# Products without a reader in seven waits of TensorE, in a two-layer decoder on one core

## The chip, the cores and the metric

The kernel runs on one core of a Trainium2 chip. The metric is the time of one execution on the device in microseconds (us); the number for a kernel is the median over its runs.

## What is computed

The reference is a decoder of two layers over x of 8 batches x 256 tokens x 256 features, float32, with a context of 8 x 77 x 256. Each layer adds three things to x, each worked out from a layer norm of x:

```python
x = x + L0_attn(ln(x), W_qkv, W_proj, b_proj)        # 16 heads of 16, a band of 64 keys to each side
x = x + L0_xattn(ln(x), ctx, ctx, wq, bq, ...)       # 16 heads of 16 over 77 context rows
x = x + L0_ffn(ln(x), Wg, W1, W2, W3)                # 8 experts, top 2, silu(h1) * h2, hidden 682
x = x + L1_attn(ln(x), gamma, beta, Wq, Wk, Wv, Wo)  # 16 heads of 64, all keys
x = x + L1_xattn(ctx, ctx, ln(x), Wv, Wk, Wq, Wo, bo)
x = x + L1_ffn(ln(x), Wr, W1, b1, W2, b2)            # 8 experts, top 2, gelu, hidden 1024
```

## The kernel before

The six parts run one after the other, each as a block of five instruction streams (TensorE, VectorE, ScalarE, GpSimd and the SyncE queue) with a barrier between blocks. In the names of the profile they are L0a, L0x, L0f, L1a, L1x and L1f. Tokens lie on the 128 partitions, two tiles to a batch.

**Self-attentions.** `attention_banded` (L0a) and `attention_quads` (L1a) go through the batches in units of heads. TensorE's program makes the first batch's things (`FIRST`: the turned rows x, then k and q, or q0 and k0), then the first scores, and then goes round the units. `make(0, "x")` waits for `xn_done`: VectorE takes the statistics of batch 0, GpSimd the reciprocal root, VectorE the normalised rows. TensorE turns them with the identity, ScalarE copies them out, and only then come the products with the weights. In L0a TensorE first waits for the weights and for `cleared` and `built` (VectorE's last step of `built` is L815); in L1a it waits for the weights, which are long there. `ps_o` is a bank that only the values write, each time with a start flag.

**Cross-attentions.** `attention_crossed` (L0x, L1x) goes through 16 units, two to a batch. The whole order of TensorE is written out in one list, `turns`; every entry takes the next of seven banks (`bank`), and before a bank is written its last user, seven entries ahead, must be done (`wait_free`). `START`, `MID` and `END` say which side jobs go with a unit: r0 turns the normalised rows of a batch for the router, r1 makes the router's logits, r2 counts with two small products the places of the chosen tokens, o is the output projection. After the last unit comes its `values`, then `TAIL`: r0, r1, o, r2 of what is left of batches 6 and 7. The router's part goes round the engines: after o, VectorE adds to x and takes statistics, GpSimd the root, ScalarE writes normalised rows (`route_norm`, L383, which also waits until the scatters of two batches before have landed, since they read the same buffer), TensorE r0, ScalarE copies, TensorE r1, ScalarE copies, VectorE picks the experts (`choose`), TensorE r2, ScalarE copies, VectorE works out slots (`slots`), GpSimd scatters the rows to the expert table with four indirect DMAs for a batch (`send`, L513). On VectorE `values` is followed by `sums` (the reciprocal, L256, and the output, L259); in the tail its order is sums(15), slots(5), choose(6), add(7), slots(6), choose(7), slots(7), then the list of blocks. On GpSimd it is send(5), route_norm(7), send(6), send(7), and a wait for the landings.

**Experts.** `moe` (L0f gated, L1f plain) loops over the blocks of 128 rows that the list names. TensorE turns the rows of block 0 (`turn_rows(0)`, L1678, which waits for `rows_landed`, the DMA of the rows, and `rows_ready`, an increment of ScalarE), then enters the loops over experts and blocks: it loads the expert's numbers into registers, waits for the weights and for ScalarE's copy of the turned rows, and makes the up products (L1686), turns the next rows, and makes the down products (L1695) into `ps_y`.

All products are float32. The lines that the change and the prediction touch: L61 to L88 the lists of `attention_crossed`, L166 `wait_out`, L177 `wait_free`, the TensorE streams of L0a and L1a ahead of `FIRST`, and that of `moe` ahead of `turn_rows(0)`.

Of the kernel before, what the change touches and what calls it, by code (L numbers as in the profile page):

```python
# [6 lines left out]
P = 128  # L7
# [8 lines left out]
B, S, D = 8, 256, 256  # L16
# [20 lines left out]
    return (n + 1) * per_block + j + 1  # L37


def attention_crossed(nc, name, env, q_scale, wq, wk, wv, wo, bq, bk, bv, bo, w_landed, route, other_loads):  # L40


# [4 lines left out]
    X, ident, neg_half, eps = env["X"], env["ident"], env["neg_half"], env["eps"]  # L47
# [3 lines left out]
    DH, GROUPS, CHUNKS, HALVES = 16, 4, 2, 2  # L51
    BANKS = 7
    PITCH = 144
    units = B * CHUNKS
# [6 lines left out]
    START = [[], [(-2, "r1")]]  # L61
    MID = [[(1, "q"), (-2, "r0")], [(1, "v"), (-1, "o"), (2, "x")]]
    END = [[], [(-2, "r2")]]
    KEYS_AT = {1: [("k", 0, 1)], 2: [("k", 1, 1)], 7: [("k", 0, 2)], 8: [("k", 1, 2)]}
    FIRST = [("c", g) for g in range(3) if turn_ctx] + [("b", 0)] * (bv is not None) + [("k", 0, 0), ("k", 1, 0), ("v", 0), ("x", 0), ("q", 0)]
    REST = [("x", 1)]
    TAIL = [("r0", B - 2), ("r1", B - 2), ("o", B - 1), ("r2", B - 2), ("r0", B - 1), ("r1", B - 1), ("r2", B - 1)]

    def part(u):
        return u // CHUNKS, u % CHUNKS  # L70
# [1 line left out]
    def of(table, u):  # L72
        b, c = part(u)
        return [(e, b + n) for n, e in table[c] if 0 <= b + n < B]

    def mid(u):
        return of(MID, u) + KEYS_AT.get(u, [])


    def four(kind, u):  # L80
        return [(kind, u, r) for r in range(GROUPS)]

    turns = FIRST + four("s", 0) + REST
    for u in range(units):
        turns += of(START, u) + (four("s", u + 1) if u + 1 < units else []) + [("m", u)] + mid(u) + four("p", u) + of(END, u)
    turns += TAIL
    at = {t: i for i, t in enumerate(turns)}
    events = [t for t in turns if t[0] not in "smpo"]  # L88
    by_scalar = [t for t in events if t[0] != "b"]
    keys_made = [t for t in events if t[0] == "k"]  # L90

# [18 lines left out]
    with ExitStack() as stack:  # L110
# [10 lines left out]
        ps_o = stack.enter_context(nc.psum_tensor(f"{name}_ps_o", [P, 512], F32))  # L121
# [43 lines left out]

        def wait_out(eng, *t):  # L166

            if t[0] == "o":
                eng.wait_ge(added, t[1] + 1)
            elif t[0] == "b":  # L170
                eng.wait_ge(bias_out, 1)
            else:
                if t[0] == "k":
                    eng.wait_ge(out_keys, keys_made.index(t) + 1)
                eng.wait_ge(out_scalar, by_scalar.index(t) + 1)

        def wait_free(eng, *turn):  # L177

            if at[turn] < BANKS:
                return  # L180
            t = turns[at[turn] - BANKS]
            if t[0] == "s":
                eng.wait_ge(max_done, maxima[t[1], t[2]])
            elif t[0] == "m":
                eng.wait_ge(shifted, t[1] + 1)
            elif t[0] == "p":
                eng.wait_ge(exp_done, t[1] * GROUPS + t[2] + 1)
            else:
                wait_out(eng, *t)
# [12 lines left out]
        with nc.Block() as block:  # L202
# [164 lines left out]
            def _(eng):  # L367
# [17 lines left out]
                    ins.then_inc(xr_done, 1)  # L385

                def take(t):
                    if t[0] in "bo":
                        return
                    src = bank(*t)  # L390
                    eng.wait_ge(made, events.index(t) + 1)
# [1 line left out]
                    w = QT_N * EXPERTS  # L393
                    if t[0] == "c":
                        b0, b1, n = batches_of(t)
                        ins = eng.activation(ct[:, :, b0:b1, :], src[:, 0:DT * n * SC].rearrange("p (t b k) -> p t b k", t=DT, k=SC), ACT.Copy)
                    elif t[0] == "k":
                        b0, b1, n = batches_of(t)
# [146 lines left out]
            def _(eng):  # L545
# [5 lines left out]
                def make(t):  # L551
                    out = bank(*t)
                    wait_free(eng, *t)
                    if t[0] == "c":
                        b0, b1, n = batches_of(t)
                        for d in range(DT):
# [47 lines left out]
                    else:  # L604
                        eng.wait_ge(both_done, t[1] + 1)
                        w = QT_N * EXPERTS
# [60 lines left out]
                for u in range(units):  # L667
                    c = u % CHUNKS
                    for t in of(START, u):
                        make(t)  # L670
                    if u + 1 < units:
                        scores(u + 1)
                    turn_tops(u)
                    for t in mid(u):
                        make(t)
                    if c == 0 and u:
                        values(u - 1)
                    turned_scores(u)
                    if c == 1:
                        values(u - 1)  # L680
                    for t in of(END, u):
                        make(t)
                values(units - 1)
                for t in TAIL:
# [6 lines left out]
def attention_banded(nc, name, env, q_scale, wq, wk, wv, wo, bo, x_landed, w_landed, other_loads):  # L691
# [37 lines left out]
    with ExitStack() as stack:  # L729
# [65 lines left out]
        with nc.Block() as block:  # L795
# [186 lines left out]
            def _(eng):  # L982
# [64 lines left out]
                def values(u):  # L1047
# [12 lines left out]
                                                 stop=(v == 1 and t == KT - 1), skip_group_check=True)  # L1060
                    ins.then_inc(values_done, 1)

                for e in FIRST:
                    make(0, e)
                scores(0)
# [18 lines left out]
def attention_quads(nc, name, env, wq, wk, wv, wo, affine, q_scale, w_landed, x_back):  # L1084
# [29 lines left out]
    with ExitStack() as stack:  # L1114
# [51 lines left out]
        with nc.Block() as block:  # L1166
# [177 lines left out]
            def _(eng):  # L1344
# [73 lines left out]
                def projection(b, q):  # L1418
# [4 lines left out]
                    if q == QT_N - 1:  # L1423
                        ins.then_inc(projected, 1)

                for e in FIRST:
                    make(0, e)
                scores(0, 0)
# [113 lines left out]
def moe(nc, name, env, gated, weights, listed, route=None, afterwards=None):  # L1542
# [23 lines left out]
    with ExitStack() as inner:  # L1566
# [50 lines left out]
        with nc.Block() as block:  # L1617
# [52 lines left out]
            def _(eng):  # L1670
# [3 lines left out]
                def turn_rows(n):  # L1674
                    eng.wait_ge(rows_landed, (n + 1) * 16)
                    eng.wait_ge(rows_ready, count(1, n - 1, 0))
                    for c in range(DT):
                        ins = eng.transpose(ps_x[:, c * P:(c + 1) * P], rows[:, c * P:(c + 1) * P], ident[:, :])  # L1678
                    ins.then_inc(rows_turned, 1)
# [10 lines left out]
                def down(n, par, c):  # L1690
# [6 lines left out]
                    if c == CHUNKS - 1:  # L1697
                        ins.then_inc(down_done, 1)

                turn_rows(0)  # L1700
                if gated:
                    eng.wait_ge(cleared, 1)
# [366 lines left out]
```

## Time and profile before

| | |
|---|---|
| median of 3 runs | 1619.08 us (1619.07 to 1624.09) |
| profiled execution, its own time | 1630.61 us |
| its span, first to last instruction | 1628.9 us |
| TensorE products busy | 1460.9 us, 90% |
| TensorE weight loads busy | 1175.9 us, 72% |
| VectorE, ScalarE, GpSimd busy | 737.9, 618.7, 488.3 us |
| mean granted clock of TensorE | 0.949 |

The profile is of one execution, and its times are counted from its first instruction. The profiler's execution is longer than the timed runs. PE is TensorE's products, PEld its weight loads (which run beside products), DVE VectorE, ACT ScalarE, POOL GpSimd. A product's end is modelled, so neighbouring products overlap by some 0.07 to 0.2 us in the rows. The granted clock is 1.00 for 2.4 GHz and 0.50 for 1.2 GHz. Ahead of the first record of the clock the column shows 1.00 whatever the level.

### The profile page before, as it was taken

How to read it: one execution, taken by the hardware profiler on the slowest of the kernel's cores; microseconds unless marked ns; L12 is line 12 of the kernel's file. 1: busy time of each engine (PE TensorE's matmuls, PEld its weight loads, DVE VectorE, ACT ScalarE, POOL GpSimd, SP SyncE). 2: the span in 40 equal slices, each digit the busy share in tenths (PEclk: the TensorE clock that was granted, in tenths of full speed). 3: DMA queues.
4: the chain of work that ended last, by engine and by line, in shares of the span. 5: the costliest groups of instructions: out<-in, count | busy, mean ns of one | idle time of the engine just before them, and what ended most of it. 6: DMA issues, size and time to landing. Idle time of an engine off the chain costs nothing. (4 is left out here: it accounts for less than half of the span.)

```text
span 1628.9 us, 34750 instructions
## 1 busy us (share of the span) xinstructions
PE 1460.9 (90%) x11818; PEld 1175.9 (72%) x11819; DVE 737.9 (45%) x2088; ACT 618.7 (38%) x1716; POOL 488.3 (30%) x755
## 2 busy tenths in 40 slices
PE   4999978996599999969999999998799948999997
PEld 3666645664599999956777777776566638999997
DVE  4566645886233333324444444444278742222222
ACT  2333326652122222214455444544266413333342
POOL 2444441344222222222322323223124431222222
PEclk9999999997799999989999999999799858999999
DMA  9900002011133342330000000000301111443331
GB/s 313 330 19 2 2 7 109 31 54 59 34 87 86 85 132 43 84 73 1 1 1 1 1 0 2 1 1 0 110 14 41 54 53 34 134 98 88 92 86 30
DMA packets 79929, 97.60 MB, mean 60 GB/s; under 512 B 10539, under 2 KB 72851, under 8 KB 79827
## 3 DMA queue, kind: packets, MB, share of 16 engines
q1 hardware_dynamic: 64915, 77.85, 15.0%
q0 software_dynamic: 13680, 17.19, 6.1%
q8 instruction: 67, 1.10, 0.3%
q10 hardware_dynamic: 1232, 1.18, 0.2%
q14 instruction: 35, 0.29, 0.1%
HBM read 57.78 MB, written 39.59 MB: 60 GB/s over the span
## 5 line engine op out<-in xcount | busy, mean ns | idle before, releaser
L1329 POOL TENSOR_TENSOR L1a_prob<-L1a_prob,L1a_rtot 128x1024 f32<-128x1024 f32 x64 | 121.1, 1893 | 284.5 <-DVE L1a_rtot L1209 284.5
L1686 PEld LDWEIGHTS L0f_ps_h<-L0f_rows_t,L0f_w_up 128*128 128x128 f32 x1584 | 184.3, 194 | 11.7 <-issue 10.3
L1686 PE MATMUL L0f_ps_h<-L0f_rows_t,L0f_w_up 128*128 128x128 f32 x1584 | 185.9, 278 | 7.1 <-issue 7.1
L1747 ACT ACTIVATE L1f_hid<-L1f_ps_h,L1f_b_up 128x128 f32<-128x128 f32 x296 | 92.4, 363 | 166.3 <-PE L1f_ps_h L1686 166.3
L1686 PEld LDWEIGHTS L1f_ps_h<-L1f_rows_t,L1f_w_up 128*128 128x128 f32 x1184 | 139.4, 194 | 3.6 <-issue 1.8
L1686 PE MATMUL L1f_ps_h<-L1f_rows_t,L1f_w_up 128*128 128x128 f32 x1184 | 139.8, 277 | 1.4 <-ACT L1f_rows_t L1723 1.4
L1695 PE MATMUL L1f_ps_y<-L1f_w_down,L1f_hid 128*128 128x256 f32 x592 | 134.0, 379 | 0.3 <-ACT L1f_hid L1747 0.3
L1274 ACT ACTIVATE L1a_prob<-L1a_ps_s,L1a_nmax 128x256 f32<-128x256 f32 x256 | 118.2, 473 | 40.5 <-DVE L1a_nmax L1204 40.5
L1695 PEld LDWEIGHTS L1f_ps_y<-L1f_w_down,L1f_hid 128*128 128x128 f32 x592 | 109.6, 190 | 13.8 <-ACT L1f_hid L1747 0.5
L960 POOL TENSOR_SCALAR_AFFINE_SELECT L0a_prob<-L0a_prob 128x128 f32<-128x128 f32 (+1 forms) x256 | 78.8, 350 | 122.2 <-ACT L0a_prob L931 122.2
L1735 ACT ACTIVATE L0f_mid<-L0f_ps_h 128x256 f32<-128x256 f32 x72 | 27.6, 384 | 190.5 <-PE L0f_ps_h L1686 172.5
L1695 PE MATMUL L0f_ps_y<-L0f_w_down,L0f_hid 128*128 128x256 f32 x432 | 99.2, 379 | 0.0
L1204 DVE TENSOR_REDUCE L1a_nmax<-L1a_ps_s 128x2 f32<-128x512 f32 x128 | 79.4, 682 | 32.2 <-PE L1a_ps_s L1385 32.2
L1398 PEld LDWEIGHTS L1a_ps_t<-ident,L1a_prob 128*128 128x128 f32 x512 | 61.5, 142 | 40.6 <-issue 31.9
L1398 PE MATMUL L1a_ps_t<-ident,L1a_prob 128*128 128x128 f32 x512 | 80.3, 280 | 7.9 <-DVE L1a_prob_t L1213 5.5
L1695 PEld LDWEIGHTS L0f_ps_y<-L0f_w_down,L0f_hid 128*128 128x128 f32 x432 | 79.3, 190 | 9.3
L1797 DVE TENSOR_TENSOR L0f_hid<-L0f_mid,L0f_ps_h 128x256 f32<-128x256 f32 x72 | 30.3, 421 | 121.7 <-ACT L0f_mid L1735 86.9
L931 ACT ACTIVATE L0a_prob<-L0a_ps 128x384 f32<-128x384 f32 x128 | 52.4, 497 | 84.8 <-PE L0a_ps L1042 84.5
L1213 DVE COPY L1a_prob_t<-L1a_ps_t 128x512 f32<-128x512 f32 x64 | 43.6, 681 | 64.0 <-PE L1a_ps_t L1398 64.0
L1656 POOL TENSOR_TENSOR L0f_turn<-eps 128x1 f32<-128x1 f32 x37 | 7.0, 188 | 216.6 <-DVE L0f_y L1819 214.5
L1284 ACT ACTIVATE L1a_prob_t<-L1a_ps_t 128x512 f32<-128x512 f32 x64 | 38.3, 598 | 86.1 <-PE L1a_ps_t L1398 86.1
L1385 PE MATMUL L1a_ps_s<-L1a_k_t,L1a_q_t 64*128 64x256 f32 x512 | 67.5, 400 | 1.6 <-DVE L1a_k_t L1198 0.9
(337 smaller groups left out, 2778.8 us busy)
## 6 DMA issues: line engine op xcount, KB each, us to landing
expert_table<-zero SPq DMA_DIRECT2D x1, 16640.0 KB, 67.8
L0f_w_up<-in_w_dram SPq DMA_DIRECT2D x8, 1408.0 KB, 6.2
L1f_w_up<-in_w_dram SPq DMA_DIRECT2D x8, 1024.0 KB, 4.9
L1f_w_down<-in_w_dram SPq DMA_DIRECT2D x8, 1024.0 KB, 7.6
L0f_w_down<-in_w_dram SPq DMA_DIRECT2D x8, 768.0 KB, 8.2
L1f_rows<-expert_table SPq DMA_DIRECT2D x39, 130.0 KB, 2.3
L0f_rows<-expert_table SPq DMA_DIRECT2D x38, 130.0 KB
sums<-X SPq DMA_DIRECT2D x8, 256.0 KB, 2.1
```

The lines of the kernel that those rows point to most:

```text
L931: eng.activation(prob[u % 2][:, r, :, :], bank("p", u, r)[:, 0:KT * W].rearrange("p (t w) -> p t w", t=KT), ACT.Exp).then_inc(exp_done, 1)
L960: ins = eng.affine_select(out=p, in_=p, compare_op=ALU.is_ge, fill=0.0, base=base, pattern=[[0, 2], [sign, n]], channel_multiplier=-sign)
L1204: eng.tensor_reduce(nmax[:, j % RING, :], src, AX.X, ALU.max, negate=True).then_inc(max_done, 1)
L1213: eng.tensor_copy(prob_t[s % 2][:, k, :], ps_t[:, :]).then_inc(even_out, 1)
L1274: ins = eng.activation(prob[:, j % RING, q, :], ps_s[:, k, q * S:(q + 1) * S], ACT.Exp, bias=nmax[:, j % RING, q:q + 1], accum_out=total[: ...
L1284: eng.activation(prob_t[s % 2][:, k, :], ps_t[:, :], ACT.Copy).then_inc(odd_out, 1)
L1329: eng.tensor_tensor(v, v, r.unsqueeze(2).to_broadcast([P, 2 * QT_N, S]), ALU.mult).then_inc(norm_done, 1)
L1385: ins = eng.matmul(ps_s[:, 2 * pair + k, q * S:(q + 1) * S], q_t[b % 2][rows, 2 * s + pair, q * P:(q + 1) * P], k_t[b % 2][rows, 2 * s + p ...
L1398: ins = eng.transpose(ps_t[:, o:o + P], prob[:, j % RING, q, c * P:(c + 1) * P], ident[:, :])
L1686: ins = eng.matmul(ps_h[:, c, o:o + P], w_up[par][:, t, w0:w0 + P], rows_t[:, t, :], start=(t == 0), stop=(t == DT - 1))
L1695: ins = eng.matmul(ps_y[:, 0:D], hid[:, c, k * P:(k + 1) * P], w_down[par][:, 2 * c + k, :], start=(c == 0 and k == 0), stop=(c == CHUNKS ...
L1747: ins = eng.activation(hid[:, c, k * P:(k + 1) * P], ps_h[:, c, k * P:(k + 1) * P], ACT.Gelu, bias=b_up[par][:, 2 * c + k:2 * c + k + 1])
```

## The change

A helper writes n products of the identity by itself; nothing reads what they write. It is called at these places of TensorE's stream: in both cross-attentions ahead of the last unit's values (10), and in the tail ahead of r0 of batch 7 (16) and of r2 of batch 7 (5), as entries "w" of the list of turns; ahead of the first turned rows of L0a (14) and of L1a (8); ahead of the first turned rows of both expert stages (9). The entries take places in the ring of banks, and the other engines skip them.

```diff
+def idle_products(eng, out, ident, n):
+
+    for _ in range(n):
+        eng.matmul(out[:, 0:P], ident[:, :], ident[:, :], start=True, stop=True)
...
+    IDLE_AT = {B * CHUNKS - 1: [("w", 10)]}
...
-    TAIL = [("r0", B - 2), ("r1", B - 2), ("o", B - 1), ("r2", B - 2), ("r0", B - 1), ("r1", B - 1), ("r2", B - 1)]
+    TAIL = [("r0", B - 2), ("r1", B - 2), ("o", B - 1), ("r2", B - 2), ("w", 16), ("r0", B - 1), ("r1", B - 1), ("w", 5), ("r2", B - 1)]
...
-        turns += of(START, u) + (four("s", u + 1) if u + 1 < units else []) + [("m", u)] + mid(u) + four("p", u) + of(END, u)
+        turns += of(START, u) + (four("s", u + 1) if u + 1 < units else []) + [("m", u)] + mid(u) + four("p", u) + of(END, u) + IDLE_AT.get(u, [])
...
-    events = [t for t in turns if t[0] not in "smpo"]
+    events = [t for t in turns if t[0] not in "smpow"]
...
         def wait_out(eng, *t):
 
+            if t[0] == "w":
+                return
...
                 def take(t):
-                    if t[0] in "bo":
+                    if t[0] in "bow":
                         return
...
                     wait_free(eng, *t)
+                    if t[0] == "w":
+                        idle_products(eng, out, ident, t[1])
+                        return
...
-                    for t in of(END, u):
+                    for t in of(END, u) + IDLE_AT.get(u, []):
                         make(t)
...
+                idle_products(eng, ps_o, ident, 14)
                 for e in FIRST:
                     make(0, e)
                 scores(0)
...
+                idle_products(eng, ps_o, ident, 8)
                 for e in FIRST:
                     make(0, e)
                 scores(0, 0)
...
+                idle_products(eng, ps_y, ident, 9)
                 turn_rows(0)
```

## Rows read from the trace of the kernel before

**Rows 1.** The page, 40 slices: granted clock of TensorE in tenths.

```profile
PEclk9999999997799999989999999999799858999999
```

**Rows 2.** Stretches: us, busy time (count) by engine, PEclk, DMA share, GB/s.

```profile
379.68:383.10 3.42, 0.95 (x12) 0.52 (x4) 3.35 (x9) 1.60 (x5) 1.20 (x4) 1.00 0.22 77
383.10:430.88 47.78, 20.62 (x98) 16.52 (x99) 15.26 (x82) 6.37 (x15) 13.94 (x19) 0.50 0.14 48
717.60:734.67 17.07, 6.74 (x17) 5.26 (x18) 2.65 (x10) 2.83 (x4) 1.98 (x5) 0.50 0.41 126
1291.04:1304.69 13.65, 13.65 (x87) 8.24 (x85) 7.91 (x31) 2.82 (x6) 5.23 (x5) 0.50 0.11 40
1308.10:1352.48 44.38, 18.61 (x89) 14.51 (x90) 16.11 (x86) 6.12 (x16) 13.83 (x18) 0.50 0.15 52
```

**Rows 3.** A stretch of L0f's first block, L0f_ps_h alone, same columns.

```profile
425.70:430.88 5.18, 5.18 (x24) 5.18 (x25) 0.42 (x1) 0.38 (x1) 0.50 0.10 26
```

**Rows 4.** The chain that ended last, a piece of L1f.

```profile
1358.32 3.57 PE L1f_ps_h L1686 x32
```

**Rows 5.** Timeline, start of L0f: start, us, engine, line, operation, count.

```profile
419.50 1.28 ACT L1717 ACT_TABLE_LOAD   x1 [12.40 <-PEq L688]
...
423.35 0.69 PE L1678 MATMUL L0f_ps_x<-ident,L0f_rows 128*128 128x128 f32 x2 [16.57 <-DMA L0f_rows<-expert_table]
...
425.70 0.57 PE L1686 MATMUL L0f_ps_h<-L0f_rows_t,L0f_w_up 128*128 128x128 f32 x1 [1.67 <-issue]
```

**Rows 6.** Timeline, start of L1a.

```profile
723.80 0.75 DVE L1174 BATCH_NORM_STATS2 L1a_stats<-X 128x6 f32<-128x256 f32 x2 [9.50 <-PEq L1825]
...
726.83 1.09 PE L1360 MATMUL L1a_ps_f<-ident,L1a_xn 128*128 128x128 f32 x4 [13.13 <-DVE L1a_xn L1184]
...
729.02 3.78 PE L1371 MATMUL L1a_ps_f<-L1a_xt,wq 128*128 128x256 f32 x8 [1.11 <-ACT L1a_xt L1264]
...
732.60 2.92 PE L1371 MATMUL L1a_ps_f<-L1a_xt,wk 128*128 128x256 f32 x8
```

**Rows 7.** Timeline of PE, end of L1x and start of L1f.

```profile
1309.28 1.93 PE L658 MATMUL L1x_ps_o<-L1x_prob,L1x_v_s 77*32 77x256 f32 x16 [1.89 <-DVE L1x_o_t L259]
...
1325.00 1.09 PE L597 MATMUL L1x_ps<-ident,L1x_xr 128*128 128x128 f32 x4 [4.13 <-ACT L1x_xr L383]
...
1347.26 0.69 PE L1678 MATMUL L1f_ps_x<-ident,L1f_rows 128*128 128x128 f32 x2 [15.71 <-DMA L1f_rows<-expert_table]
1349.32 5.33 PE L1686 MATMUL L1f_ps_h<-L1f_rows_t,L1f_w_up 128*128 128x128 f32 x32 [1.37 <-ACT L1f_rows_t L1723]
```

**Rows 8.** Timeline of PE, end of L0x.

```profile
378.15 1.07 PE L658 MATMUL L0x_ps_o<-L0x_prob,L0x_v_s 77*32 77x256 f32 x16
...
383.83 1.93 PE L658 MATMUL L0x_ps_o<-L0x_prob,L0x_v_s 77*32 77x256 f32 x16 [3.19 <-DVE L0x_o_t L259]
...
400.23 1.09 PE L597 MATMUL L0x_ps<-ident,L0x_xr 128*128 128x128 f32 x4 [4.81 <-ACT L0x_xr L383]
402.10 1.85 PE L602 MATMUL L0x_ps<-wr,L0x_xr_t 128*128 128x8 f32 x8 [0.78 <-ACT L0x_xr_t L427]
405.77 0.58 PE L608 MATMUL L0x_ps<-L0x_both,before 128*128 128x16 f32 x2 [1.83 <-DVE L0x_both L295]
```

**Rows 9.** Timeline of DVE, end of L0x.

```profile
387.52 1.76 DVE L256 RECIPROCAL L0x_rsum<-L0x_ps_o 128x256 f32<-128x256 f32 x1 [3.84 <-PE L0x_ps_o L658]
```

**Rows 10.** Timeline of POOL, end of L0x.

```profile
395.49 0.96 POOL L513 DMA_INDIRECT expert_table<-L0x_xr,L0x_slot_i  x1 [0.30 <-issue]
```

**Rows 11.** Timeline of ACT, end of L0x.

```profile
399.00 1.09 ACT L383 ACTIVATE L0x_xr<-X,L0x_r_shift_by,L0x_r_rstd 128x256 f32<-128x256 f32 x2 [3.25 <-DMA expert_table<-L0x_xr,L0x_slot_i]
```

**Rows 12.** Timeline, start of L0a.

```profile
12.20 0.17 DVE L815 TENSOR_SCALAR L0a_scale<-L0a_mask 128x2 f32<-128x2 f32 x1
...
15.31 1.09 PE L995 MATMUL L0a_ps<-ident,L0a_xn 128*128 128x128 f32 x4 [15.31 <-DVE L0a_xn L831]
...
18.43 3.38 PE L1007 MATMUL L0a_ps<-L0a_xt,wk 128*128 128x256 f32 x8 [2.03 <-ACT L0a_xt L916]
```

## The prediction

> **What bounds the kernel now.** I read the 40 slices first: TensorE is the busiest engine and its granted clock is at full level in most slices, but dips in slices 10, 11, 18, 29 and 32 to 34 [rows 1]. Those are the joints between the stages. Then the table of stretches, cut where the clock changes: 47.78, 17.07, 13.65 and 44.38 us at 0.50, the lower of the two levels, 1.2 GHz against 2.4 [rows 2]. In the first of these TensorE is busy for only 20.62 us, so the most that a full clock could save there is about half of that, and only where TensorE's own work ends the wait of others. In the row just before it, at full clock, TensorE works 0.95 us of 3.42; then the clock falls. The change fills such holes with work, so that the clock stays up or is up sooner. So I price each hole: how long it is, what ends it, how long the products take in it at either level, and what of the work behind it gets shorter.
>
> **The price of a product.** A 128x128 float32 product is two instructions (L1686 has 16 calls and 32 instructions in one block). At half clock 24 instructions take 5.18 us [rows 3], so a product takes 0.43 us; at full clock 32 take 3.57 us [rows 4], so 0.223 us. That the products make the clock rise is not seen for these operands; for runs of ordinary products it is: work begins at 425.70, 729.02 and 1349.32 [rows 5 to 7], and the full clock comes at 430.88, 734.67 and 1352.48 [rows 2], 5.2, 5.65 and 3.2 us later. I take 3.2 to 5.7 us as the spread of that lag, 4.4 as its middle. Where it falls in one run is chance, so each term is a mean over it.
>
> **End of the first cross attention (L0x).** TensorE stands 3.19 us before the last unit's values, for a DVE result [rows 8]. Ten products at full clock take 2.23 us: hidden, and the fall at 383.1 should not come. The values then take what a unit's took at 378.15, 1.07 us for the first half and as much for the sums, 2.1 us [rows 8], not 3.64 (from 383.83 to shortly before 387.52, where DVE's reciprocal starts [rows 9]): 1.5 us gained. Is it on the path? Behind the values come reciprocal and slots on DVE, then POOL's four scatters, the last of which ends at 396.45 [rows 10], then ScalarE's copy at 399.00, which waited for the scatter's landing [rows 11], then the router's rows at 400.23 [rows 8]. The whole chain starts with the values, so it moves up by the 1.5 us. The output projection is shortened too, by nearly 2 us, but POOL is still scattering then: nothing more is gained by it. The 16 products stand in the hole of 4.81 us ahead of 400.23: 3.57 us at full clock, hidden; at half clock 6.9 us, 2.1 over. The last five stand in the hole of 1.83 us: 1.1 us or 2.2 us. At full clock all of the last three router steps would shrink, 1.09, 1.85 and about 1.0 us [rows 8] to a bit more than half, 1.7 us in all. But after the 16 products TensorE stands idle again for about 3 us, as long as the wait that let the clock fall above, so I count 0.5 of these 1.7 and 0.1 lost to the five. Sum: -1.9, ends -3.2 and +2.4 (nothing kept: 2.1 and 0.3 over). The new entries also take places in the ring of banks, so the rows of batch 6 now wait for batch 6 to be added; they need that sum anyway, so this costs nothing.
>
> **End of the second (L1x).** Same order, but the hole ahead of the values is 1.89 us and that ahead of the last rows 4.13 [rows 7]. Ten products at full clock are 0.35 over the first; 1.5 comes back in the values, and the later steps give 0.3, the five lose 0.1. In some phases this attention runs at half clock just before (1291.04 to 1304.69 [rows 2]); there the ten products take 4.3 us and lose more than they bring. I take -1.2; ends -2.9 and +3.45 (0.35, 2.8 and 0.3 over).
>
> **First rows of the experts.** TensorE leaves the barrier with the other engines (ScalarE at 419.50 [rows 5]) and has three semaphore steps, so nine products run from about 420.1 to 424.0 at half clock. The rows land at 423.35. Their turn comes 0.65 late, ScalarE's copy of it too; but TensorE's loop set-up holds the first product to 425.70 ("issue"), so this is hidden. With the lag counted from 420.1 the clock is up between 423.3 and 425.8, ahead of the work. Before, 5.18 us of work ran at half clock: 2.6 us to gain here, 2.2 at the mean lag. Since the wait of 1.67 us may let it fall again, -1.5; the end is -2.6. In L1f nine products run from about 1344.7 to 1348.6, and rows land at 1347.26: the turn is up to 1.3 late and the copy that released the first product [rows 7] some 0.4 late, unless the clock rises within the products. The first block shrinks from 5.33 to 3.57, 1.8. I take -1.2. No row shows how many instructions TensorE's sequencer can run ahead. If the 36 instructions stopped it, set-up would start after them and cost 0.65 and 1.3 us; those are the upper ends. By the nearest rows (the set-up runs while the turn is executed) I take none. The Trainium skill, page "TensorE: Matmul & The Clock Gate", table at its top, gives the engine a queue of 64; by that the sum is without this cost.
>
> **First tokens.** L1a: the barrier is left at 723.80, the rows come at 726.83 [rows 6]. Eight products at half clock end at 727.25, 0.4 late. The clock is up between 727 and 729.5, so the wq and wk products, 3.78 and 2.92 us [rows 6], take 1.89 each: up to 2.9 gained, more with the turn. DVE's copy of the keys, the scores and all other work of the stage stand behind them, so it counts. Mean over the lag, less the delay: -1.8; ends -3.3 and +0.4. L0a: TensorE is let go at about 12.4 by DVE's L815 and waits until 15.31 [rows 12]. Fourteen products take 6.0 us at half clock: the end lies between 17 and 18.45, so the first turn is 1.7 to 3.1 late. And behind it stand ScalarE's 2.03 us of table load and copy before wk. At full clock wk takes 1.89 and not 3.38, the turn 0.6 and not 1.09: 2.0 back. But the clock may fall in the 2.03 us. So this one loses: +0.6, ends -0.7 and +3.1.
>
> **Sum.** -1.9 -1.2 -1.5 -1.2 -1.8 +0.6 = -7.0 us. The profiled execution took 1630.61 us with a span of 1628.9, so 1623.6 for it; that time is 11.5 over the median of 1619.08, and I carry the difference over: 1612.1. A measurement here can tell about 0.3%, 4.9 us, from no change.
>
> **The rivals.** First: the clock rises in the products and falls again before the work. The starts of L0f, L1f and L1a then gain nothing; the tails and L0a's loss remain, -2.5, 1616.6. For it: waits of 1.1 to 2.0 us stand between products and work; against it: with the products ahead, TensorE is idle far less than at 379.68 to 383.10.
>
> Second, slower: the products of the identity by itself do not move the clock. Then all run as dead time at half clock: L0a +3.1, L0x 2.1 and 0.3, L1x 0.35, 2.8 and 0.3, L1a 0.4, L1f 0.4: +9.8, 1628.9. It decides in the 16 products: if they take 6.9 us and not 3.57, the tails lose. For it: the turns by identity at 15.31 and 726.83 each ran 1.09 us and no rise followed them directly; against it: these are too short to tell, and the products are ordinary ones. The Trainium skill, page "TensorE: Matmul & The Clock Gate", section "Part 4: PE-mode transpose", says that transposes by identity do not bring the clock to its upper level as other work does; if the products count as those do, this rival is the outcome. No row shows it for products that are not transposes.
>
> Third: all lags fall well and the tails keep the full clock: the lower ends sum to -14.5, 1604.6.
>
> **How the numbers follow.** Forecast 0.62, its own range 1606.5 to 1616; first rival 0.22; second 0.08; third 0.08. Below 1614.2 lie the third and some nine tenths of the forecast: 0.65. Above 1623.9 the second, 0.08. The rest, 0.27, is within 0.3%. The range leaves out the second rival and the edge of the third: 1604.5 to 1620.
>
> **What would show it.** In the profile after: products in the hole at 380.6 and no fall at 383; values at 2.1 us a unit; the 16 products in about 3.6 us; then the rows of batch 7 about 1.5 us sooner after the values' start as counted from 378; the low stretches shorter by the waits' ends; wq of L1a at 1.9 us; the first expert block at 5.07 and 3.57; the turn of L0a some 2 us later. Wrong would be: 0.43 us a product in the 16, a low stretch that begins where it did, or gains upstream that POOL's scatters swallow.

## The result, and the profile after

| | before | after |
|---|---|---|
| median | 1619.43 us (20 runs, 1612.85 to 1625.2) | 1612.51 us (20 runs, 1608.23 to 1615.02) |
| ratio of the times | | 0.9954, interval 0.9944 to 0.9965 |
| profiled execution, its own time | 1630.61 us | 1608.48 us |
| its span | 1628.9 us | 1606.8 us |
| mean granted clock | 0.949 | 0.971 |

The kernel is faster by 6.9 us; the forecast was 7.0. The two profiled executions differ by 22.1 us, so most of that is not the change: that of before is slower than all 20 timed runs, with low clock in places that the change does not touch (51.2 us at 0.50 outside the three joints below; after, 37.5). That of after lies under its median, so a profiled execution is not always the longer one. Stages must therefore be compared over several executions, which the experiments give.

The 40 slices of the page after, clock of TensorE in tenths, to set beside [rows 1]:

```profile
PEclk9999998999799999989999999999899979999999
```

The stretches of low clock at the three joints, from the table of stretches after (time, busy time and count of PE, PEld, DVE, ACT, POOL, clock, DMA share, GB/s):

```profile
402.91:423.39 20.48, 7.22 (x34) 6.73 (x32) 6.50 (x39) 1.61 (x4) 5.52 (x7) 0.50 0.15 52
713.52:723.76 10.24, 3.60 (x17) 3.63 (x18) 2.58 (x10) 0.00 (x0) 1.10 (x3) 0.50 0.68 213
1307.44:1327.92 20.48, 7.18 (x32) 6.43 (x31) 6.25 (x38) 1.57 (x3) 5.52 (x7) 0.50 0.17 53
```

The stretches of 47.78, 17.07 and 44.38 us [rows 2] have become 20.48, 10.24 and 20.48. What is left of them holds hardly anything but the products themselves and the wait between the stages, where TensorE has nothing to do.

The end of L0x, the timeline of PE after (start, us, line, operation, count, idle before and its releaser):

```profile
384.14 2.48 PE L43 MATMUL L0x_ps<-ident 128*128 128x128 f32 x20
386.55 1.07 PE L670 MATMUL L0x_ps_o<-L0x_prob,L0x_v_s 77*32 77x256 f32 x16
387.44 1.05 PE L670 MATMUL L0x_ps_o<-L0x_prob,half_ones 77*32 77x256 f32 x16
...
390.92 1.97 PE L602 MATMUL L0x_ps<-wo,L0x_o_t 128*128 128x256 f32 x8
...
394.23 3.82 PE L43 MATMUL L0x_ps<-ident 128*128 128x128 f32 x32
400.35 0.63 PE L609 MATMUL L0x_ps<-ident,L0x_xr 128*128 128x128 f32 x4 [2.30 <-ACT L0x_xr L392]
401.67 1.06 PE L614 MATMUL L0x_ps<-wr,L0x_xr_t 128*128 128x8 f32 x8 [0.69 <-ACT L0x_xr_t L436]
402.58 2.19 PE L43 MATMUL L0x_ps<-ident 128*128 128x128 f32 x10
404.75 0.58 PE L620 MATMUL L0x_ps<-L0x_both,before 128*128 128x16 f32 x2
```

The clock does not fall ahead of the values: 1.07 and 1.05 us in place of the 1.93 of [rows 8] for the first half alone. From the start of the values to r0 of batch 7 it was 16.4 us (383.83 to 400.23) and is 13.8 (386.55 to 400.35). From r0 to the first product of r2 it was 5.54 and is 4.40: the clock held through the idle 2.30 us behind the 16 products and fell only at 402.91, among the last five.

The starts of L0f, L1a and L1f, same view:

```profile
419.01 4.18 PE L43 MATMUL L0f_ps_y<-ident 128*128 128x128 f32 x18 [13.26 <-PEq L700]
422.99 0.58 PE L1692 MATMUL L0f_ps_x<-ident,L0f_rows 128*128 128x128 f32 x2
424.14 1.04 PE L1700 MATMUL L0f_ps_h<-L0f_rows_t,L0f_w_up 128*128 128x128 f32 x7 [0.57 <-ACT L0f_rows_t L1738]
...
720.16 3.74 PE L43 MATMUL L1a_ps_o<-ident 128*128 128x128 f32 x16 [10.28 <-PEq L1840]
723.71 0.64 PE L1373 MATMUL L1a_ps_f<-ident,L1a_xn 128*128 128x128 f32 x4
725.45 1.99 PE L1384 MATMUL L1a_ps_f<-L1a_xt,wq 128*128 128x256 f32 x8 [1.11 <-ACT L1a_xt L1277]
...
1323.29 4.18 PE L43 MATMUL L1f_ps_y<-ident 128*128 128x128 f32 x18 [13.16 <-PEq L700]
1327.26 0.63 PE L1692 MATMUL L1f_ps_x<-ident,L1f_rows 128*128 128x128 f32 x2
1328.46 3.83 PE L1700 MATMUL L1f_ps_h<-L1f_rows_t,L1f_w_up 128*128 128x128 f32 x32 [0.57 <-ACT L1f_rows_t L1738]
```

The clock is up at 423.39, 723.76 and 1327.92 (the stretches above), that is 4.4, 3.6 and 4.6 us after the first product, and the work behind finds it so: wq 1.99 us for 3.78, the first 32 up instructions of L1f 3.83 for 5.33 [rows 6, 7].

The start of L0a, same view:

```profile
13.93 4.94 PE L43 MATMUL L0a_ps_o<-ident 128*128 128x128 f32 x28 [13.93 <-DMA bo<-in_bo_dram]
18.70 0.60 PE L1007 MATMUL L0a_ps<-ident,L0a_xn 128*128 128x128 f32 x4
21.33 1.99 PE L1019 MATMUL L0a_ps<-L0a_xt,wk 128*128 128x256 f32 x8 [2.03 <-ACT L0a_xt L928]
```

Here the turn is 3.4 us late (15.31 before [rows 12]), wk 2.9 late, and 1.4 of that comes back in wk. TensorE was not let go at 12.4 but at 13.93, by the landing of a load.

### The profile page after: what moved, and what is told of

Its sections match the earlier page's. It is cut to its first block and busy times, and to the rows that moved or that the text cites. A ratio compares the mean times of both kernels' runs of the same rounds, so it can differ in the third digit from the quotient of the medians.

```text
span 1606.8 us, 35155 instructions
## 1 busy us (share of the span) xinstructions
PE 1464.4 (91%) x12022; PEld 1188.7 (74%) x12023; DVE 737.5 (46%) x2088; ACT 619.5 (39%) x1716; POOL 488.2 (30%) x755
## 5 line engine op out<-in xcount | busy, mean ns | idle before, releaser
L1700 PEld LDWEIGHTS L0f_ps_h<-L0f_rows_t,L0f_w_up 128*128 128x128 f32 x1584 | 181.9, 192 | 10.8 <-issue 9.4
L1700 PE MATMUL L0f_ps_h<-L0f_rows_t,L0f_w_up 128*128 128x128 f32 x1584 | 183.5, 275 | 6.2 <-issue 5.7
L1700 PEld LDWEIGHTS L1f_ps_h<-L1f_rows_t,L1f_w_up 128*128 128x128 f32 x1184 | 137.9, 192 | 2.8 <-issue 1.0
L1700 PE MATMUL L1f_ps_h<-L1f_rows_t,L1f_w_up 128*128 128x128 f32 x1184 | 138.3, 275 | 0.6 <-ACT L1f_rows_t L1738 0.6
```

The lines of the kernel that those rows point to most:

```text
L1700: ins = eng.matmul(ps_h[:, c, o:o + P], w_up[par][:, t, w0:w0 + P], rows_t[:, t, :], start=(t == 0), stop=(t == DT - 1))
```

## The experiments

Each kernel was compared with the kernel before in the same set of runs on one chip; the ratios have 95% intervals. There are three sets: the first holds the four kernels with one kind of place, the second those without the 14, with transposes, with the split and with the starts of the cross attentions, and the third the rest. The first set ran on another chip than the other two.

**One place at a time.** Four kernels keep the products of one kind of place only. For the tails the products ahead of `FIRST` and `turn_rows(0)` are gone:

```diff
-                idle_products(eng, ps_o, ident, 14)
-                idle_products(eng, ps_o, ident, 8)
-                idle_products(eng, ps_y, ident, 9)
```

> Only the products in the two cross attentions stay (10, 16 and 5 in each); those ahead of the experts and the self-attentions are gone. Theory A, the clock is kept up through the tail: the forecast's two terms, -1.9 and -1.2, so about 3.1 us under the kernel before (1616.3 beside 1619.4); the last values take about 2.1 us and the span of each tail from its values to the first router step of batch 7 goes from 16.4 and 15.7 us to some 14 to 15. Theory B, the products are dead time and the clock stays down: 4.1 us of products per tail at most half hidden, about 5 us over. Theory C, the clock falls again before the work it should help: the values alone gain, the same 3 us under.

Measured: 1615.64 us against 1620.15, ratio 0.9974 (0.9952 to 0.9996). Both tails take 25.01 us from the last turned scores to their end. From the values to r0 of batch 7 it is 13.9 and 13.8 us, and from there to r2 4.3 and 4.5 us where before it was 5.5: the clock is kept through the last router steps, which is theory A and not C.

The next three keep the nine products of each expert stage, the eight of the second self-attention, and the 14 of the first; in all three `IDLE_AT` is empty and `TAIL` as before:

```diff
-    IDLE_AT = {B * CHUNKS - 1: [("w", 10)]}
+    IDLE_AT = {}
...
-    TAIL = [("r0", B - 2), ("r1", B - 2), ("o", B - 1), ("r2", B - 2), ("w", 16), ("r0", B - 1), ("r1", B - 1), ("w", 5), ("r2", B - 1)]
+    TAIL = [("r0", B - 2), ("r1", B - 2), ("o", B - 1), ("r2", B - 2), ("r0", B - 1), ("r1", B - 1), ("r2", B - 1)]
```

> Only the nine products ahead of each expert stage stay. Theory A, the clock has risen when the first up projection begins: -1.5 and -1.2, about 2.7 us under the kernel before, with a first up block of 3.6 us in at least the second expert stage and the clock at full within about 5 us of the first product. Theory B, the products don't move the clock: +0.2 each, about +0.4. Theory C, it rises in them and falls again before the up projection: 0, the same as before.

> Only the eight products ahead of the second self-attention stay. Theory A: wq and wk run at the full clock, -1.8 us; from the start of wq to the first scores 4.6 to 5.6 us instead of 7.4. Theory B: +0.2. Theory C: 0. So the times of the three lie within 2 us, too near for the medians alone, and the stage's own rows decide.

> Only the 14 products ahead of the first self-attention stay. Theory A as forecast: the turn of x comes some 2 us late and wq and wk are faster by about as much, +0.6 us. If the products start only when TensorE did before plus nothing is hidden, the profile of the changed kernel's 3.4 us of delay less 1.9 us on wq and wk makes +1.5. Theory B (no gain of clock): +3.1. So a time at or over the kernel before, by 0.6 to 3.

Measured: experts 1619.47, 0.9991 (0.9967 to 1.0015); second self-attention 1617.67, 0.9987 (0.9967 to 1.0006); first self-attention 1620.88, 1.001 (0.9989 to 1.0032). None of the three times by itself tells the theories apart, so the rows must. The first up block of L1f with experts alone, and wq of L1a with the second self-attention alone, timelines of PE:

```profile
1336.49 3.84 PE L1698 MATMUL L1f_ps_h<-L1f_rows_t,L1f_w_up 128*128 128x128 f32 x32 [0.57 <-ACT L1f_rows_t L1736]
...
728.76 1.99 PE L1383 MATMUL L1a_ps_f<-L1a_xt,wq 128*128 128x256 f32 x8 [1.11 <-ACT L1a_xt L1276]
```

They stand at 5.33 and 3.78 us in [rows 6, 7]: theory A in both. With the first self-attention alone wk takes 1.99 us for 3.38 and begins 2.4 us later than in [rows 12]. The kernel with experts alone also shows the tail of L0x without products, a second execution of what [rows 8] show:

```profile
381.52 1.94 PE L670 MATMUL L0x_ps_o<-L0x_prob,L0x_v_s 77*32 77x256 f32 x16 [1.88 <-DVE L0x_o_t L268]
383.20 1.97 PE L670 MATMUL L0x_ps_o<-L0x_prob,half_ones 77*32 77x256 f32 x16
...
397.94 1.09 PE L609 MATMUL L0x_ps<-ident,L0x_xr 128*128 128x128 f32 x4 [4.82 <-ACT L0x_xr L392]
```

**Without the 14 of the first self-attention.**

```diff
-                idle_products(eng, ps_o, ident, 14)
```

> The change without the 14 products ahead of the first self-attention. By the forecast's term for them (+0.6) it is 0.6 us under the changed kernel, by the +1.0 to +1.5 us that wq's end shows in two profiles 1 to 1.5 us: 1611 to 1612. If the early products also spare the clock something later (rival), it is level with the changed kernel or slower.

Measured: 1606.05 against 1617.44, ratio 0.9921 (0.9904 to 0.9938). That is below the 0.9954 of the first comparison by more than was expected, but the changed kernel itself, measured again below, has 0.9939 with an interval that overlaps this one: the times do not show what the 14 cost.

**Transposes in place of products.** This tries the premise of the second rival with the kind of instruction that was in doubt:

```diff
-    for _ in range(n):
-        eng.matmul(out[:, 0:P], ident[:, :], ident[:, :], start=True, stop=True)
+    for _ in range(2 * n):
+        eng.transpose(out[:, 0:P], ident[:, :], ident[:, :])
```

> Each product becomes two transposes of the same 128x128 identity, so TensorE is as long busy and waits in the same places, but with another kind of instruction. Rival 2 of the prediction had such columns not move the clock; here it is put to the test. If a transpose keeps and raises the clock as a product does: the changed kernel's time, 1612 to 1613, with values of 2.1 us in the cross attentions' tails and the clock at full within about 5 us ahead of both expert stages. If it does not: the clock stays at half there, values of 3.7 to 3.9 us, first up blocks of 5.2 us or more, and 1622 to 1629, slower than the kernel before.

Measured: 1607.99 against 1617.44, ratio 0.9935 (0.9915 to 0.9955). The start of L1a in this kernel, first by stretches, then the timeline of PE:

```profile
712.33:722.57 10.24, 3.23 (x16) 3.27 (x17) 2.25 (x8) 0.00 (x0) 1.10 (x3) 0.50 0.77 211
722.57:730.00 7.43, 5.45 (x32) 4.48 (x33) 1.09 (x4) 2.90 (x4) 0.87 (x2) 1.00 0.01 4
```

```profile
719.34 3.51 PE L43 MATMUL L1a_ps_o<-ident 128*128 128x128 f32 x16 [10.33 <-PEq L1840]
722.68 0.60 PE L1373 MATMUL L1a_ps_f<-ident,L1a_xn 128*128 128x128 f32 x4
724.39 1.99 PE L1384 MATMUL L1a_ps_f<-L1a_xt,wq 128*128 128x256 f32 x8 [1.11 <-ACT L1a_xt L1277]
```

In the low stretch TensorE did nothing but the 16 transposes with their weight loads, and the clock rose at 722.57. Nor did it fall ahead of the last values of L0x, which take 1.07 and 1.05 us here too. So transposes of 128x128 float32 move the clock as products do. The Trainium skill, page "TensorE: Matmul & The Clock Gate", section "Part 4: PE-mode transpose", says that they do not; this trace does not agree, and the measurement decides.

**The first self-attention, set otherwise.**

```diff
-                idle_products(eng, ps_o, ident, 14)
+                idle_products(eng, ps_o, ident, 6)
                 for e in FIRST:
                     make(0, e)
+                    if e == "x":
+                        idle_products(eng, ps_o, ident, 4)
```

> The changed kernel with its first 14 products set otherwise: 6 ahead of the turn of x (2.6 us at half clock, the hole that the set-up leaves), 4 between that turn and wk (1.7 us in a gap of 2.03). The turn then starts within half a microsecond of its place before, wk at its old place or up to 0.7 us later, and wk and wq are at the full clock if the ten products and the turn have raised it by then: wq ends at 22.1 to 23.5 us in place of 25.05 and 24.58, 1 to 2.5 us under the changed kernel. If ten in two lots don't raise it, wk takes 3.4 us and the end is that of before, 23.5 to 24.

Measured: 1604.39 against 1617.44, ratio 0.9919 (0.9898 to 0.9941), 1.7 us under the kernel without the 14 in the same set, which the intervals do not part. Its start of L0a, timeline of PE:

```profile
13.57 2.93 PE L43 MATMUL L0a_ps_o<-ident 128*128 128x128 f32 x12 [13.57 <-DMA bo<-in_bo_dram]
16.29 1.06 PE L1007 MATMUL L0a_ps<-ident,L0a_xn 128*128 128x128 f32 x4
17.14 1.91 PE L43 MATMUL L0a_ps_o<-ident 128*128 128x128 f32 x8
19.38 1.99 PE L1019 MATMUL L0a_ps<-L0a_xt,wk 128*128 128x256 f32 x8 [0.32 <-ACT L0a_xt L928]
```

The turn is 1.0 us late, more than expected, because the load releases TensorE at 13.57; wk starts 0.95 later than in [rows 12] and ends at 21.4, where before it ended at 21.8.

**The changed kernel again, and its tails with ten only.** The first is unchanged; the second has the `TAIL` of before and keeps `IDLE_AT`.

> The changed kernel itself, once more, beside the kernels of this call. Its six places, each measured from one fixed event to the next in the profiles so far, add to -11.5 us (two tails -3.3 and -2.7, two expert stages -2.5 and -1.3, the second self-attention -2.3, the first +0.5), where its first comparison showed -6.9. If the rows give the whole effect and the rest was the draw of the clock elsewhere, the ratio is 0.992 to 0.995 here; if something outside the six places gives 4 us back each time, it is 0.9955 again or over.

> The changed kernel without the 16 and the 5 products late in the cross attentions' tails; the ten ahead of the last values stay. From the last turned scores to the end of the tail the profiles show 25.0 us with all three lots and 27.7 to 28.3 without any. If the late lots only fill a wait, as the forecast mostly had it (0.25 us gained per tail), the tail stays at 25.0 to 25.3 and the time level with the changed kernel. If they carry the clock through the last router steps, the tail is about 26.1 (5.54 us from r0 to r2 of batch 7 in place of 4.40) and the time 2.2 us over it.

Measured, same set: 1610.03 and 1610.96 against 1621.12, ratios 0.9939 (0.9921 to 0.9957) and 0.9940 (0.9922 to 0.9957). The first lies where it was expected if the six places carry the whole effect, but its interval does not exclude the other case. The time cannot part the two kernels (0.9 us, where 2.2 were expected), the rows can: with ten only both tails take 26.07 and 26.06 us, as expected if the late lots carry the clock. The end of L0x with ten only, timeline of PE:

```profile
400.44 1.09 PE L609 MATMUL L0x_ps<-ident,L0x_xr 128*128 128x128 f32 x4 [5.97 <-ACT L0x_xr L392]
402.31 1.85 PE L614 MATMUL L0x_ps<-wr,L0x_xr_t 128*128 128x8 f32 x8 [0.78 <-ACT L0x_xr_t L436]
405.89 0.61 PE L620 MATMUL L0x_ps<-L0x_both,before 128*128 128x16 f32 x2 [1.74 <-DVE L0x_both L304]
```

From r0 to r2 5.45 us, where all three lots gave 4.40. The repeat also shows what the first rival describes, at one place, the start of L0a (stretches, then timeline of PE):

```profile
18.80:22.21 3.41, 1.38 (x10) 1.11 (x10) 0.00 (x0) 1.88 (x2) 0.00 (x0) 1.00 1.04 314
22.21:25.60 3.39, 3.39 (x10) 2.68 (x9) 0.35 (x1) 0.00 (x0) 0.00 (x0) 0.50 1.03 422
```

```profile
13.26 6.02 PE L43 MATMUL L0a_ps_o<-ident 128*128 128x128 f32 x28 [13.26 <-DMA bo<-in_bo_dram]
19.11 0.60 PE L1007 MATMUL L0a_ps<-ident,L0a_xn 128*128 128x128 f32 x4
21.75 3.36 PE L1019 MATMUL L0a_ps<-L0a_xt,wk 128*128 128x256 f32 x8 [2.03 <-ACT L0a_xt L928]
```

The clock rose by the end of the products and fell at 22.21, after the wait of 2.03 us: wk takes 3.36 us and begins 3.3 later than before. That happened in two of the five profiles with 14 there (this one and ten-only).

**All places over all profiles.** For each place the time from a fixed event to a fixed event, in every profile with and without its products (the kernel of transposes counts as with), in us. Ten-only is left out of the tails, and the last kernel of this section, which splits the nine, out of the expert stages. L0a: to the first scores; tails: last turned scores to the end of the stage; experts: end of the stage ahead to their own end; L1a: end of L0f to the first scores.

```
place          without: mean (range), n        with: mean (range), n          difference   forecast
tail of L0x     28.66 (28.31 to 29.66), 4       25.39 (24.98 to 26.25), 9      -3.3         -1.9
tail of L1x     27.89 (27.67 to 28.40), 4       25.02 (24.88 to 25.21), 9      -2.9         -1.2
L0f            306.34 (305.09 to 306.92), 4    304.24 (303.74 to 305.96), 9    -2.1         -1.5
L1f            288.88 (288.33 to 289.57), 4    287.90 (287.02 to 290.87), 9    -1.0         -1.2
L1a             22.58 (22.13 to 23.00), 4       20.16 (19.71 to 20.57), 10     -2.4         -1.8
L0a, 14         25.60 (25.08 to 26.53), 5       26.90 (25.59 to 28.69), 5      +1.3         +0.6
L0a, 6 and 4                                    24.17 (23.54 to 24.64), 4      -1.4
```

The sum for the change is -10.4 us.

**More of it.** If products in a wait are worth their place, other waits should pay too. In the changed kernel the clock also falls at the ends of both self-attentions and the starts of both cross attentions. The end of L1a there, timeline of PE:

```profile
1138.91 3.68 PE L1427 MATMUL L1a_ps_o<-L1a_prob_t,L1a_v_s 128*64 128x256 f32 x16 [0.73 <-issue]
1143.27 9.00 PE L1434 MATMUL L1a_ps_o<-wo,L1a_o_t 128*128 128x256 f32 x32 [0.69 <-ACT L1a_o_t L1293]
```

Three kernels build on the split. The ends alone:

```diff
                         for e in plan(b, s, k):
                             make(*e)
+                        if b == B - 1 and s >= STEPS - 2:
+                            for ev in events[-2:]:
+                                taken(eng, ev)
+                            idle_products(eng, ps_f[:, 0, :], ident, 3)
...
+                    if u == units - 1:
+                        wait_free(eng, "p", u, 0)
+                        idle_products(eng, bank("p", u, 0), ident, 7)
                     turned_scores(u)
...
+                wait_free(eng, "e", B - 1, "o")
+                idle_products(eng, bank("e", B - 1, "o"), ident, 8)
                 values(units - 1)
+                idle_products(eng, bank("e", B - 1, "o"), ident, 9)
                 make(B - 1, "o")
```

> The kernel with more products, without those in the first waits of the cross attentions: those at the ends of the two self-attentions stay. By the rows of its profile beside the changed kernel's: at the end of the second self-attention 4.0 us (15.6 against 19.6 from its last four turns to the last projection), at the end of the first 2.1 (10.3 against 12.4). So about 6 us under the split, 1598 to 1599, if these ends carry most of it; if the starts of the cross attentions carry more than 3 us, it lies over 1600.

Measured: 1601.05 against 1621.12, ratio 0.9888 (0.9869 to 0.9906), 9.0 us under the changed kernel in the same set. The split gives 2.7 of these by the table (26.90 less 24.17), so the ends about 6, the difference that was expected. The time itself missed the 1598 to 1599, which was taken from the set before, where the kernel before stood at 1617.44; over 1600 was to mean that the starts of the cross attentions carry more than 3 us, and the kernels below bear that out.

With the starts of the cross attentions as well:

```diff
                 for t in FIRST:
                     make(t)
+                    idle_products(eng, ps_o, ident, {("x", 0): 5, ("q", 0): 3}.get(t, 0))
                 scores(0)
+                idle_products(eng, ps_o, ident, 6)
...
                     turned_scores(u)
+                    if u == 0:
+                        idle_products(eng, ps_o, ident, 7)
```

> The kernel of the split, with more products in other waits: three after each of the last eight turns of the second self-attention, 7, 8 and 9 in the last three waits of the first, and 5, 3, 6 and 7 in the first four waits of each cross attention. If products in any wait keep the clock (theory A): in the changed kernel's profile the clock fell at 235.66, 245.90, 262.96, 269.79, 1136.78, 1160.67 and 1167.50 us, and the work in those stretches took longer by about 2 + 1 + 1.5 + 1.5 + 4 + 1.5 + 1.5 us; half to two thirds of these 13 come back, 6 to 9 us under the split. If they only lengthen the waits where the clock is not at full when they begin: 0 to 5 us over it. If the waits are not on the path that sets the end, 0.

Measured: 1595.85 against 1617.44, ratio 0.9864 (0.9843 to 0.9886), 8.5 us under the split in the same set.

And the nine of the experts split:

```diff
-                idle_products(eng, ps_y, ident, 9)
+                idle_products(eng, ps_y, ident, 6)
                 turn_rows(0)
+                idle_products(eng, ps_y, ident, 4)
```

> The kernel with more products, and the nine ahead of each expert stage set as 6 ahead of the first turn and 4 behind it. In the profiles the nine end about 1 us after the rows would let the turn begin (the turn 17.2 us after the end of the tail in place of 15.9 and 16.6), and the first up projection begins at the same moment all the same (18.2 to 18.9 without products, 18.4 with). If the turn's lateness is still on the path: 0.5 us gained per stage, 1 us in all under the kernel with more products. If something else lets the up projection begin: 0.

Measured: 1595.59 against 1621.12, ratio 0.9841 (0.9824 to 0.9859): faster than both kernels of the case, by 25.5 and 14.4 us in the same set. It is 5.5 us under the kernel with the ends alone, which is the part of the starts of the cross attentions and whatever the split of the nine gives. Its end of L1a, timeline of PE:

```profile
1131.90 1.95 PE L1439 MATMUL L1a_ps_o<-L1a_prob_t,L1a_v_s 128*64 128x256 f32 x16
...
1134.53 7.17 PE L1446 MATMUL L1a_ps_o<-wo,L1a_o_t 128*128 128x256 f32 x32 [0.69 <-ACT L1a_o_t L1305]
```

The last values take 1.95 us for 3.68 and the projection 7.17 for 9.00, 3.6 us together. Whether the split of the nine adds to it stays open: the first expert stage takes 303.63 us by the measure of the table, the second 286.25, both below the lower ends of the ranges, but it is one profile, and the kernel with the nine in one lot was timed in another set.

## Why the prediction was right, and where its steps were not

**The bound and the premise held.** The waits let the clock fall, products in them keep it or raise it, and the work behind gets shorter. The second rival (products of the identity don't move the clock) fell: the 16 products of the tail take 3.82 us, not 6.9, and the clock is up 3.3 to 4.6 us after the first product of each of the four starts, within the 3.2 to 5.7 that rows of before gave. Over the other profiles it is 2.7 to 5.5 us, but for two starts: the clock came 9.4 us after the first product in L0f of the kernel with more products, and 9.5 us in L1f with ten only. They are the upper ends, 305.96 and 290.87, in the table.

**The total was right, the terms were not.** The forecast's -7.0 meets the first comparison's -6.9, but the places add to -10.4. The repeat has the ratio 0.9939; both intervals together leave 0.9944 to 0.9957, or -9.1 to -7.0 us. So the match of -7.0 and -6.9 is in part luck. Part of the rest lies between L0a's first scores and the last turned scores of L0x, where the change has no instruction: 350.99 us in the mean of five profiles (before and the four with one place each), 353.45 in that of five others (the changed kernel twice, without the 14, with transposes, with ten only). The granted clock parts the two groups: in that stretch it is at 0.50 for 10.2 to 13.7 us in the first five and for 20.5 to 23.9 in the others, all of it around the joint of L0a and L0x. The change does not: the kernel with the tails alone and the one without the 14 run the same instructions up to there, and take 349.87 and 353.19 us; the first self-attention alone and ten-only do likewise, at 351.28 and 353.33. So these 2.5 us are not the work of the change but of a clock that falls, now longer and now shorter, in waits that the change leaves open. The chip may have a part in it, as the pairs ran on two; but the split, on the second chip, has 350.98 us with 13.7 us at 0.50. What is left between the sum and the times stays open.

**The steps that failed are the sizes of the two tails**, -3.3 and -2.9 where the sum had -1.9 and -1.2. Two things were under-counted and one was left out. First, the last router steps: I counted 0.5 of 1.7 us, since I expected the clock to fall in the idle time behind the 16 products. With all three lots r0 to r2 takes 4.40 us in place of 5.54, and ten-only, in one profile, shows that the 16 and 5 are what gives it, 1.1 us in each tail. Where the clock falls earlier than that, the L0x tail is 26.1 to 26.25 (three profiles of nine). Second, what stands behind the values: I took their own 1.5 us alone, and the start of r0 came sooner after that of the values by 2.6 us in L0x and 1.9 in L1x (15.72 and 13.81). The output projection is nearly 2 us shorter and, as predicted, POOL's scatters end no sooner by it; the timelines of POOL and of ACT after show them:

```profile
396.51 0.96 POOL L522 DMA_INDIRECT expert_table<-L0x_xr,L0x_slot_i  x1 [0.30 <-issue]
397.49 0.21 POOL L498 TENSOR_TENSOR L0x_r_veps<-L0x_r_mv,eps 128x2 f32<-128x2 f32 x1
...
398.86 0.22 POOL L501 TENSOR_SCALAR L0x_r_shift_by<-L0x_r_offset 128x2 f32<-128x2 f32 x1
```

```profile
399.12 1.09 ACT L392 ACTIVATE L0x_xr<-X,L0x_r_shift_by,L0x_r_rstd 128x256 f32<-128x256 f32 x2 [4.41 <-POOL L0x_r_shift_by L501]
```

But the releaser of this copy has changed: in [rows 11] it waited for the landing of the scatters, 2.55 us after POOL had done with the last (396.45 to 399.00); now the landing is there sooner, and POOL's own four steps release it, 1.65 us after the last scatter (397.47 to 399.12). That is 0.9 us that no term had. The last scatter landed 2.4 to 2.5 us after its end in the three profiles without products that record it, and 1.5 to 1.7 in seven with them. A likely reason is SyncE's store of the sum of batch 7 (256 KB), which follows the projection; its timeline before, then after:

```profile
395.50 0.36 SPq L209 DMA_DIRECT2D sums<-X  x1
...
394.41 0.36 SPq L218 DMA_DIRECT2D sums<-X  x1
```

Before, it is issued as POOL begins its last scatter [rows 10], after, 2.1 us ahead of it (396.51); so it is in all four profiles without products in this tail, and 1.8 to 2.1 us ahead in all ten with them. Then the shorter projection, which the prediction put at nothing, does pay. No run moves the store alone, so this is not shown.

Left out was the price of the ten in L0x: the forecast had them hidden in the 3.19 us of [rows 8], but in the other three profiles without products that hole is shorter (1.88 us above), and the values begin 0.4 us later with the ten (5.77 us after the last turned scores for 5.40). L1x's lesser term rested on ten products at half clock, 4.3 us; no profile with products shows it.

**The starts** went as worked out, but L0f and L1a gave more than their terms. In L0f the discount for a fall in the wait was too large: -2.1 is nearer to the 2.2 at the mean lag than to -1.5. In L1a -2.4 lies between the term of -1.8 and the "up to 2.9" of wq and wk. No profile of an expert stage or of L1a shows a rise that was lost again before the work. That the 36 instructions (18 of products, 18 weight loads) would not hold up TensorE's set-up is shown too: the first up product waits 0.57 us for ScalarE's copy and no longer for "issue" [rows 5]. The Trainium skill, page "TensorE: Matmul & The Clock Gate", table at its top, gives the engine a queue of 64; the trace agrees, as the 36 held nothing up.

**L0a lost, as predicted, but more.** The step that failed is the release: 12.4 us by [rows 12], while the row of the changed kernel names the landing of `bo` at 13.93; in eight of the nine profiles with products there it is that landing, at 12.84 to 13.93, and once VectorE, at 12.52. In the trace of before the landing was hidden behind the rows of x at 15.31, so the hole was mostly 1.4 to 2.5 us long and not 2.9. And in two profiles of five the clock fell again before wk. Hence +1.3 in place of +0.6, with the range of the bounds (-0.7 to +3.1) holding all but the worst, +3.6 over the profile of before (28.69 against 25.08). By the rows the change is better without the 14 (25.60 us for 26.90) and better still with 6 and 4 (24.17); the intervals of the three times overlap.

**The first rival** (the clock rises and falls again) was seen at L0a only. **The third** (all falls well, -14.5) was not reached: the change gave -6.9 us and, in the repeat, -11.1.

## What to carry to other kernels

Where TensorE waits some microseconds ahead of work that others wait for, products without a reader in that wait can be worth more than their own time: read from the stretches whether the clock falls there, and count the products at half clock against the hole that is left when every release is known, loads included. Set them on both sides of a step if a second wait follows, as 6 and 4 did, by the rows, where 14 in one lot lost. Over a kernel of many stages the joints add up: with 19 more waits filled, and L0a's and the experts' lots split, the gain in one set of runs went from 11.1 to 25.5 us.

## What the runs showed that was not expected

Transposes by the identity moved the clock as ordinary products did: 16 of them in 3.51 us raised it at 722.57, and the kernel with transposes alone had the ratio 0.9935. From the first product to the upper level it took 2.7 to 5.5 us at 37 starts of stages, but 9.4 and 9.5 us at two more. And a load that no row of before named as anyone's releaser, `bo`, became the releaser of TensorE's first instruction as soon as something stood ahead of the rows that had hidden it.
